# Sampling a deformable convolution image by image, with one product of 512 columns for half an image

## The chip, the cores and the metric

The kernel runs on one core of a Trainium2 chip. The metric is the device time of one execution in microseconds; the median of several runs is compared. Engines: TensorE (PE, with its weight loads PEld), VectorE (DVE), ScalarE (ACT), GpSimd (POOL) and SyncE (SP), each with its own queue, in order.

## What is computed

Sixteen images of 32 channels and 32 x 32 places go through four layers, each with a normalisation of every channel of an image before it and a residual sum after it: L0, a router that sends patches to two of eight experts; L1, a modulated deformable 3x3 convolution; L2, a state-space block with a gated unit; L3, a 7x7 depthwise convolution with an MLP. The change touches L1 alone:

```python
om = _conv3x3(x, w_om, b_om)                 # offsets dy, dx and a mask for each of 9 taps
py = base_y[None] + dy
px = base_x[None] + dx
...                                          # y0, x0 = floor; fy, fx = the rest
sampled = gather_corner(y0, x0, (1 - fy) * (1 - fx)) + gather_corner(y0, x0 + 1, (1 - fy) * fx) \
        + gather_corner(y0 + 1, x0, fy * (1 - fx)) + gather_corner(y0 + 1, x0 + 1, fy * fx)
sampled = sampled * mask[:, None]
out = jnp.einsum('bckhw,ock->bohw', sampled, w.reshape(CO, C, K2))
return out + b[None, :, None, None]
```

Then a batch normalisation with given statistics and a relu.

## The kernel before

Everything is float32. Four images (GI = 4) form a step: their 4 x 32 channels lie on the 128 partitions, and 1024 places on the free axis, in two halves of 512 (HALF). There are four steps (NS = 4).

The work on one step is cut into three stages: A (L0, and of L1 the offsets, the indices `idx`, the shares `cw` of the four corners and a table in HBM in which each row holds the four corners of a place), B (the sampling of L1 and its product) and C (L2 and L3). One body of the program does A of the next step, B of this one and C of the last, so that there are five bodies after the first A: A+B, twice A+B+C, B+C, C. Within a body the order of the work is written out by hand and is the same for all engines: `order_b` gives each part of B a time t from 0 to 32, and the lists `A_PLACES` and `C_PLACES` spread the parts of A and C over the same t (the parts of l0 closely from t = 17 to 22.5; those of L2 from 3 to 17; the taps of L3 from 17.5 to 28.5). Each engine walks this order and waits at semaphores.

B has 32 samples. Sample t is one tile of 128 places (j, NT = 8 in an image) of one image (g). Before the change `j, g = divmod(t, GI)`: tile 0 of the four images, then tile 1 of the four, and so on. For a sample:

- GpSimd (`sample`, L620 to 638) issues nine gathers, one for each tap, of 128 rows of 512 bytes into `gt[:, g]`, a ring of four slots. It waits until VectorE is done with the sample four before (`smp_ready`). Through `idx_ready` it also waits for the indices.
- VectorE (`sample`, L1034 to 1045) waits for the nine gathers, multiplies by the shares (L1038), adds twice (L1039, L1044) and leaves 288 columns in `sm`.
- TensorE (`turn`, L1283 to 1289) transposes them in three blocks into bank 3; ScalarE (`turn`, L720 to 730) copies them to `st[:, g]`.
- When the four images of a tile are there (t a multiple of 4), TensorE (`dcn`, L1291 to 1299) multiplies: for each of three blocks of taps, four products of 128 columns, one for each image, each on its own 32 partitions of bank 4. The step signals `st_used`, for which ScalarE waits before it overwrites `st`.
- After four tiles, twice in a body, bank 4 is full: ScalarE (`dcn`, L732 to 738) applies batch normalisation and relu to 128 x 512, and VectorE (`dcn`, L1047 to 1052) adds the result to `X`.

A float32 product appears as two MATMUL records in the trace, a transpose as one. Near the end of a body VectorE copies the next step's indices and shares over the old ones in two parts (`swap`): tiles 0 to 6 at t = 27.9, tile 7 at t = 32. The class `Banks` (L85 to 116) counts the uses of each bank of PSUM: `vacant` waits until the use before has been read, `filled` until TensorE has written, `read` until the reader is done.

## Time and profile before

| | |
|---|---|
| median of 3 runs | 1914.44 us (1912.62 to 1920.05) |
| span of the profiled execution | 2385.4 us (nothing is recorded for it outside the span) |
| TensorE busy | 1477.8 us, 62% of the span |
| VectorE busy | 902.8 us, 38% |
| ScalarE busy | 513.5 us, 22% |
| GpSimd busy | 1200.2 us, 50% |
| mean granted TensorE clock | 0.782 of 2.4 GHz |
| DMA | 45 GB/s |

The profiled execution is 471 us longer than the median run. How to read the rows: a line Lnnn is a line of the kernel printed above. "A <- B" in idle time means that the engine stood idle before A and that B ended it. "remote" and "another core or an unknown queue" stand for a releaser that the profile can't name; this program has one core. "issue" is time in which nothing shown was waited for. Ends of matmuls are modelled from their size, their starts are recorded.

### The profile page before, as it was taken

What the parts mean: (1) busy time and instruction counts of PE and PEld (TensorE: products, weight loads), DVE (VectorE), ACT (ScalarE), POOL (GpSimd) and SP (SyncE); (2) the same over time, 40 slices, a digit from 0 to 9 for tenths busy, and PEclk for the clock granted to TensorE, in tenths of its full rate; (3) what the DMA queues carried; (4) which work ended last, traced back from release to release, by engine and by line L of the source; (5) the groups of instructions that cost most, each with busy time, mean ns of one, the idle gap of its engine ahead of it and who ended that gap; (6) DMA issues with size and microseconds to landing.
All of it is one profiled execution on the core that took longest, in us unless ns stands there. A gap on an engine that the chain in (4) does not pass through costs nothing.

```text
span 2385.4 us, 17778 instructions
## 1 busy us (share of the span) xinstructions
PE 1477.8 (62%) x5782; PEld 846.0 (35%) x5782; DVE 902.8 (38%) x1416; ACT 513.5 (22%) x823; POOL 1200.2 (50%) x1393
## 2 busy tenths in 40 slices
PE   6973323465257966774578985674339684138988
PEld 5842222353133433542244443542114231013433
DVE  3532322234242332575332333576313227441235
ACT  2220000112022223112322322112302221023343
POOL 7126675556744644565654654465664546740000
PEclk9976555677578988886678998786669886568999
DMA  4021111112121111112131111112131111111000
GB/s 169 1 56 43 41 51 39 39 34 80 52 65 35 41 29 35 38 38 76 49 74 32 41 37 33 34 47 66 51 80 32 37 32 43 53 32 44 1 0 9
DMA packets 66784, 106.71 MB, mean 45 GB/s; under 512 B 20480, under 2 KB 43904, under 8 KB 66304
## 3 DMA queue, kind: packets, MB, share of 16 engines
q0 software_dynamic: 36864, 75.57, 11.8%
q1 hardware_dynamic: 29248, 26.81, 4.0%
q10 hardware_dynamic: 576, 3.15, 0.3%
q8 instruction: 49, 0.80, 0.1%
q14 instruction: 47, 0.39, 0.1%
HBM read 83.16 MB, written 13.89 MB: 41 GB/s over the span
## 4 chain that ended last, share of the span: by engine, by line
PE 35%; another core or an unknown queue 28%; issue 14%; DVE 9%; ACT 5%; POOL 3%; DMA 1%; DVEq 0%; SPq 0%; ACTq 0%; POOLq 0%
PE bank L1326 9%; PE bank L1311 8%; PE bank L1226 4%; POOL gt L635 3%; PE bank L1357 3%; PE bank L1236 2%; DVE gt L1038 2%; DVE rb L1117 2%; PE bank L1331 2%; PE bank L1266 2%; PE bank L1344 1%; PE bank L1288 1%; PE bank L1385 1%; DVE gt L1039 1%
## 5 line engine op out<-in xcount | busy, mean ns | idle before, releaser
L635 POOL DMA_INDIRECT gt<-corner_table,idx x1152 | 1147.6, 996 | 920.0 <-DVE sm L1044 490.9
L1226 PE MATMUL bank<-xp,w_sb 128*128 128x256 f32 x1024 | 310.4, 452 | 119.1 <-issue 50.9
L1326 PE MATMUL bank<-yg,wts 128*128 128x512 f32 x512 | 257.3, 647 | 46.9 <-ACT tg L758 38.1
L1226 PEld LDWEIGHTS bank<-xp,w_sb 128*128 128x128 f32 x1024 | 221.5, 229 | 179.1 <-issue 66.2
L1311 PE MATMUL bank<-u,wk 128*128 128x512 f32 x512 | 240.9, 620 | 9.0 <-DMA u<-sqb 9.0
L941 DVE SCALAR_TENSOR_TENSOR he<-he,bank 128x512 f32<-128x512 f32 x128 | 87.7, 685 | 399.2 <-ACT he L692 194.1
L1236 PE MATMUL bank<-w_sb,he 128*128 128x128 f32 x1024 | 159.5, 301 | 115.5 <-issue 101.8
L1357 PE MATMUL bank<-xp,musq 128*128 128x512 f32 x212 | 131.0, 765 | 145.5 <-issue 82.4
L1236 PEld LDWEIGHTS bank<-w_sb,he 128*128 128x128 f32 x1024 | 154.8, 216 | 129.8 <-issue 120.6
L1288 PE MATMUL bank<-cst,sm 128*128 128x128 f32 x384 | 82.5, 330 | 189.2 <-DVE sm L1044 84.5
L1038 DVE TENSOR_TENSOR gt<-gt,cw 128x1152 f32<-128x1152 f32 x128 | 173.2, 1353 | 52.9 <-DMA gt<-corner_table,idx 35.4
L1067 DVE SCALAR_TENSOR_TENSOR tg<-tg,ae 128x512 f32<-128x512 f32 x64 | 44.4, 693 | 360.3 <-ACT ae L762 281.0
L692 ACT ACTIVATE he<-bank 128x512 f32<-128x512 f32 x128 | 76.3, 596 | 454.0 <-remote 281.7
L1326 PEld LDWEIGHTS bank<-yg,wts 128*128 128x128 f32 x512 | 103.9, 209 | 178.9 <-issue 133.0
L1117 DVE SCALAR_TENSOR_TENSOR rb<-xp,par,rb 128x1024 f32<-128x1024 f32 x135 | 167.3, 1284 | 0.1
L730 ACT ACTIVATE st<-bank 128x384 f32<-128x384 f32 x128 | 62.1, 485 | 451.2 <-remote 268.0
L1311 PEld LDWEIGHTS bank<-u,wk 128*128 128x128 f32 x512 | 98.3, 198 | 121.2 <-issue 111.3
L1288 PEld LDWEIGHTS bank<-cst,sm 128*128 128x128 f32 x384 | 53.9, 167 | 243.6 <-issue 138.7
L1357 PEld LDWEIGHTS bank<-xp,musq 128*128 128x128 f32 x212 | 46.6, 236 | 200.4 <-issue 131.7
L1297 PE MATMUL bank<-st,wts 128*32 128x128 f32 x768 | 38.7, 354 | 120.1 <-ACT st L730 66.7
L954 DVE SCALAR_TENSOR_TENSOR acc<-bank,gate,acc 128x128 f32<-128x128 f32 x224 | 68.0, 345 | 105.4 <-remote 87.8
L1039 DVE TENSOR_TENSOR gt<-gt 128x576 f32<-128x576 f32 x128 | 97.0, 758 | 4.4
(185 smaller groups left out, 1258.2 us busy)
## 6 DMA issues: line engine op xcount, KB each, us to landing
gt<-corner_table,idx POOLq DMA_INDIRECT x1152
corner_table<-tb SPq DMA_DIRECT2D x45, 256.0 KB, 5.6
u<-sqb SPq DMA_DIRECT2D x64, 128.0 KB
w_sb<-w ACTq DMA_DIRECT2D x2, 1024.0 KB, 9.2
out<-X SPq DMA_DIRECT2D x8, 256.0 KB
X<-x SPq DMA_DIRECT2D x1, 1536.0 KB, 18.8
wts<-weights SPq DMA_DIRECT2D x1, 1446.0 KB, 15.3
w_sb<-w ACTq DMA_DIRECT2D x2, 512.0 KB, 12.1
```

The costliest lines, as they stand in the source:

```text
L635: pool.indirect_dma_start(gt[:, g, k].rearrange("p a c -> p (a c)"), None, table, bass.IndirectOffsetOnAxis(ap=idx[:, j, g * KK + k:g * KK ...
L692: act.activation(he[:, u % 2], psum[0][:, :], ACT.Tanh, scale=0.5).then_inc(free[0], 1)
L941: stt(out=he[:, u % 2], in0=he[:, u % 2], scalar=1.0, in1=psum[1][:, :], op0=ALU.add, op1=ALU.mult).then_inc(free[1], 1)
L1038: ch.then(tt(rows, rows, share.unsqueeze(2).to_broadcast([P, 4 * KK, C]), ALU.mult))
L1039: ch.then(tt(gt[:, g, :, 0:2], gt[:, g, :, 0:2], gt[:, g, :, 2:4], ALU.add))
L1117: op = stt(out=y, in0=win, scalar=weight, in1=y, op0=ALU.mult, op1=ALU.add)
L1226: op = mm(psum[b][:, h * TOK:(h + 1) * TOK], w1_sb[:, e, first + h], xp[:, g], start=True, stop=True)
L1236: op = mm(psum[2][:, t * D0:(t + 1) * D0], he[:, u % 2, h * TOK + t * P:h * TOK + (t + 1) * P], w2_sb[:, e, h], start=h == 0, stop=h == 1)
L1288: op = pe.transpose(psum[3][:, k * P:(k + 1) * P], sm[:, t % 2, k * P:(k + 1) * P], ident)
L1311: op = mm(o[:, :], wk[:, t, d], u4[:, g, at:at + HALF], start=t == 0, stop=t == JJ - 1 and n > 0)
L1326: op = mm(psum[B2.bank(name)][:, :], w_glu[:, k, col + d * P:col + (d + 1) * P], yg[:, c % 2, k], start=k == 0, stop=k == NB2 - 1)
L1357: op = mm(psum[B2.bank(("tap", n))][:, :], diag[:, i % DRING], xp3_v[:, y0:y0 + H // 2, t % K7:t % K7 + W], start=i == 0, stop=i == many - 1)
```

## The change

The order of the 32 samples becomes `g, j = divmod(t, NT)`: all eight tiles of image 0, then those of image 1, and so on. Slots of `gt` are taken in turn, `t % GRING`, four as before. Four tiles in a row of one image (half an image) are turned into one buffer `st` of 3 blocks x 512 columns, and `dcn(m)`, m = 0 to 7, multiplies them in one product of 512 columns for each block, three in all, onto the 32 partitions of this image in bank 4. After each, ScalarE's relu and VectorE's add run on the 32 partitions of this image, eight times in a body. Bank 4 is used eight times in a body instead of twice, and `st_used` goes: its part is taken by the signal of the full bank. `swap` copies images 0 to 2 first and image 3 last.

```diff
 def plan_b():
-    plan = []
-    for half in range(2):
-        plan.append((("dcn", half), 4))
-        plan += [(("sampled", half * 4 + j, g), 3) for j in range(4) for g in range(GI)]
-    return plan
+    return [(("dcn", m), 4) for m in range(2 * GI)] + [(("sampled", t), 3) for t in range(NT * GI)]
...
-        if t and t % GI == 0:
-            parts.append((t, "dcn", t // GI - 1))
+        if t and t % NJ == 0:
+            parts.append((t, "dcn", t // NJ - 1))
...
-        gt = sb("gt", [P, GI, KK, 4, C])
+        gt = sb("gt", [P, GRING, KK, 4, C])
-        st = sb("st", [P, GI, 3 * P])
+        st = sb("st", [P, 3, HALF])
...
             def sample(s, t):   # GpSimd
-                j, g = divmod(t, GI)
-                if j in (0, NT - 1) and g == 0:
-                    pool.wait_ge(S["idx_ready"], s * 2 + 1 + j // (NT - 1))
+                g, j = divmod(t, NT)
+                if g in (0, GI - 1) and j == 0:
+                    pool.wait_ge(S["idx_ready"], s * 2 + 1 + g // (GI - 1))
...
             def turn(s, t):     # ScalarE
-                j, g = divmod(t, GI)
-                B1.filled(act, s, ("sampled", j, g))
-                if g == 0:
-                    if j % 4:
-                        act.wait_ge(S["st_used"], s * 6 + j // 4 * 3 + j % 4)
-                    elif j:
-                        B1.filled(act, s, ("dcn", 0))
+                m, j = divmod(t, NJ)
+                B1.filled(act, s, ("sampled", t))
+                if j == 0:
+                    if m:
+                        B1.filled(act, s, ("dcn", m - 1))
                     else:
                         B1.last_step_filled(act, s, 4)
-                act.activation(st[:, g], psum[3][:, 0:3 * P], ACT.Copy).then_inc(free[3], 1)
+                act.activation(st[:, :, j * P:(j + 1) * P], psum[3][:, 0:3 * P].rearrange("p (k n) -> p k n", k=3),
+                               ACT.Copy).then_inc(free[3], 1)
-            def dcn(s, j):
-                if j % 4 == 3:
-                    n = j // 4
-                    B1.filled(act, s, ("dcn", n))
-                    act.wait_ge(S["x1_added"], FROM + s * 2 + n)
-                    act.activation(r1[:, :], psum[4][:, :], ACT.Relu, bias=bi1[:, :], scale=sc1[:, :])\
-                       .then_inc(free[4], 1)
+            def dcn(s, m):
+                image = slice(m // 2 * C, (m // 2 + 1) * C)
+                B1.filled(act, s, ("dcn", m))
+                act.wait_ge(S["x1_added"], FROM + s * 2 * GI + m)
+                act.activation(r1[image, :], psum[4][image, :], ACT.Relu, bias=bi1[image, :], scale=sc1[image, :])\
+                   .then_inc(free[4], 1)
...
             def swap(s, last):  # VectorE
-                j = slice(NT - 1, NT) if last else slice(0, NT - 1)
+                k = slice((GI - 1) * KK, NK) if last else slice(0, (GI - 1) * KK)
...
-            def dcn(s, j):
-                if j % 4 == 3:
-                    n = j // 4
-                    B1.read(dve, s, ("dcn", n))
-                    xh = X[:, bass.ds(s, 1), n * HALF:(n + 1) * HALF].rearrange("p o n -> p (o n)")
-                    tt(xh, xh, r1[:, :], ALU.add).then_inc(S["x1_added"], 1)
+            def dcn(s, m):
+                g, n = divmod(m, 2)
+                image = slice(g * C, (g + 1) * C)
+                B1.read(dve, s, ("dcn", m))
+                xh = X[image, bass.ds(s, 1), n * HALF:(n + 1) * HALF].rearrange("p o n -> p (o n)")
+                tt(xh, xh, r1[image, :], ALU.add).then_inc(S["x1_added"], 1)
...
-            def dcn(s, j):      # TensorE
-                if j % 4 == 0:
-                    B1.vacant(pe, s, ("dcn", j // 4))
-                B1.read(pe, s, ("sampled", j, GI - 1))
+            def dcn(s, m):
+                g = m // 2
+                B1.vacant(pe, s, ("dcn", m))
+                B1.read(pe, s, ("sampled", (m + 1) * NJ - 1))
                 for k in range(3):
-                    for g in range(GI):
-                        op = mm(psum[4][g * C:(g + 1) * C, j % 4 * P:(j % 4 + 1) * P], w_dcn[:, k],
-                                st[:, g, k * P:(k + 1) * P], start=k == 0, stop=k == 2)
-                op.then_inc(full[4] if j % 4 == 3 else S["st_used"], 1)
+                    op = mm(psum[4][g * C:(g + 1) * C, :], w_dcn[:, k], st[:, k], start=k == 0, stop=k == 2)
+                op.then_inc(full[4], 1)
```

## Rows read from the trace of the kernel before

**Rows 1.** The page: the chain that ended last, shares of the span by engine.

```profile
PE 35%; another core or an unknown queue 28%; issue 14%; DVE 9%; ACT 5%; POOL 3%; DMA 1%; DVEq 0%; SPq 0%; ACTq 0%; POOLq 0%
```

**Rows 2.** Timeline, 925 to 950: start us, busy us, engine, line, operation, count [idle before, releaser].

```profile
934.92 0.59 PEld L1297 LDWEIGHTS bank<-st,wts 128*32 128x32 f32 x24 [1.79 <-issue]
934.92 0.86 PE L1297 MATMUL bank<-st,wts 128*32 128x128 f32 x24 [1.55 <-issue]
...
935.72 1.99 PE L1226 MATMUL bank<-xp,w_sb 128*128 128x256 f32 x8
...
943.01 0.78 ACT L737 ACTIVATE r<-bank,bi,sc 128x512 f32<-128x512 f32 x1 [8.13 <-remote]
```

**Rows 3.** Groups by line: shapes, count | busy us, mean ns | idle before, releasers.

```profile
L730 ACT ACTIVATE st<-bank 128x384 f32<-128x384 f32 x128 | 62.1, 485 | 451.2 <-remote 268.0 <-issue 96.3 <-PE bank L1288 86.8
```

**Rows 4.** Windows by stage: span; PE, PEld, DVE, ACT, POOL busy us; clock, DMA share, GB/s.

```profile
0.00:159.60 159.60, 123.84 (x678) 100.03 (x682) 68.50 (x174) 37.85 (x63) 52.65 (x242) 0.95 0.23 78
159.60:668.00 508.40, 205.59 (x988) 153.44 (x980) 147.49 (x272) 53.48 (x93) 318.62 (x324) 0.62 0.17 47
668.00:1196.00 528.00, 360.14 (x1422) 206.17 (x1423) 224.17 (x346) 126.97 (x203) 289.40 (x288) 0.82 0.17 46
1196.00:1722.00 526.00, 358.56 (x1411) 203.18 (x1410) 224.74 (x347) 124.67 (x200) 289.99 (x289) 0.82 0.17 46
1722.00:2161.00 439.00, 232.78 (x772) 101.38 (x772) 164.90 (x193) 90.48 (x146) 249.59 (x252) 0.74 0.17 44
2161.00:2385.00 224.00, 196.90 (x520) 81.80 (x520) 72.97 (x87) 80.02 (x121) 0.00 (x0) 0.93 0.05 12
```

**Rows 5.** Gathers: line L635 (ns min/median/max, first and last start us); two of the timeline.

```profile
L635 POOL DMA_INDIRECT gt<-corner_table,idx x1152: 938/944/2158, 159.6 to 2134.3; - x192
...
203.52 0.94 POOL L635 DMA_INDIRECT gt<-corner_table,idx  x1 [0.30 <-issue]
204.77 0.94 POOL L635 DMA_INDIRECT gt<-corner_table,idx  x1 [0.30 <-issue]
```

**Rows 6.** Groups by line: the gathers, the relu and one form of the add.

```profile
L635 POOL DMA_INDIRECT gt<-corner_table,idx x1152 | 1147.6, 996 | 920.0 <-DVE sm L1044 490.9 <-issue 429.1
...
L737 ACT ACTIVATE r<-bank,bi,sc 128x512 f32<-128x512 f32 x8 | 6.2, 777 | 59.9 <-remote 57.3 <-PE bank L1297 2.6
...
L1052 DVE TENSOR_TENSOR X<-X,r 128x512 f32<-128x512 f32 x4 | 2.8, 692 | 57.7 <-ACT r L737 57.7
```

**Rows 7.** Windows within the second body of B: samples 3 to 17, then 18 to 23.

```profile
707.40:974.90 267.50, 199.14 (x727) 103.62 (x726) 82.15 (x126) 69.56 (x108) 140.64 (x144) 0.88 0.13 36
974.90:1055.30 80.40, 59.80 (x294) 45.27 (x294) 54.05 (x86) 12.63 (x24) 43.99 (x43) 0.86 0.13 35
```

**Rows 8.** Timeline: a dcn product at 803, and one at 863 with what follows.

```profile
803.48 1.51 PE L1297 MATMUL bank<-st,wts 128*32 128x128 f32 x24 [3.22 <-ACT st L730]
...
863.24 0.86 PE L1297 MATMUL bank<-st,wts 128*32 128x128 f32 x24 [2.30 <-issue]
...
864.03 8.83 PE L1311 MATMUL bank<-u,wk 128*128 128x512 f32 x16
```

**Rows 9.** Timeline: products of 512 columns, full width and on 32 columns of the array.

```profile
851.86 3.60 PE L1326 MATMUL bank<-yg,wts 128*128 128x512 f32 x8
...
929.25 1.93 PE L1344 MATMUL bank<-sqb,cst 128*32 128x512 f32 x16
```

**Rows 10.** Timeline, 1001 to 1030: TensorE and VectorE at t = 20.

```profile
1002.57 0.86 PE L1297 MATMUL bank<-st,wts 128*32 128x128 f32 x24 [0.58 <-ACT st L730]
...
1003.36 1.99 PE L1226 MATMUL bank<-xp,w_sb 128*128 128x256 f32 x8
1003.42 1.35 DVE L1038 TENSOR_TENSOR gt<-gt,cw 128x1152 f32<-128x1152 f32 x1
```

**Rows 11.** Timeline, 2152 to 2172: the last relu of L1.

```profile
2159.75 0.78 ACT L737 ACTIVATE r<-bank,bi,sc 128x512 f32<-128x512 f32 x1 [0.98 <-PE bank L1297]
```

More of the change, by code:

```diff
@@ L31 @@
 NT = HW // P
+NJ = HALF // P
+GRING = 4
 DM = 256
@@ L413, in build @@
             xn0_ready max_ready exp_ready
-            xpad_ready om_ready mask_ready idx_ready smp_ready st_used x1_added
+            xpad_ready om_ready mask_ready idx_ready smp_ready x1_added
             u_ready glu_done sq_ready ln2_ready rstd2_ready x2_added
@@ L420, in build @@
         u_in = [sem(f"u_in{g}") for g in range(GI)]
-        gathered = [sem(f"gathered{g}") for g in range(GI)]
+        gathered = [sem(f"gathered{i}") for i in range(GRING)]
         block = ctx.enter_context(nc.Block())
@@ L629, in sample @@
                         pool.wait_ge(table_out[i], FROM + (s + 1) * 16 * len(range(i, TQ, TRING)))
-                if not isinstance(s, int) or s or t >= GI:
-                    pool.wait_ge(S["smp_ready"], FROM + s * NT * GI + t - GI + 1)
+                if not isinstance(s, int) or s or t >= GRING:
+                    pool.wait_ge(S["smp_ready"], FROM + s * NT * GI + t - GRING + 1)
                 hold(pool)
@@ L635, in sample @@
                     pool.indirect_dma_start(
-                        gt[:, g, k].rearrange("p a c -> p (a c)"), None, table,
+                        gt[:, t % GRING, k].rearrange("p a c -> p (a c)"), None, table,
                         bass.IndirectOffsetOnAxis(ap=idx[:, j, g * KK + k:g * KK + k + 1], axis=0),
-                    ).then_inc(gathered[g], 16)
+                    ).then_inc(gathered[t % GRING], 16)
             run(pool, dict(sample=sample))
@@ L1033, in sample @@
             def sample(s, t):
-                j, g = divmod(t, GI)
-                dve.wait_ge(gathered[g], (s * NT + j + 1) * 16 * KK)
-                rows = gt[:, g].rearrange("p k a c -> p (k a) c")
+                g, j = divmod(t, NT)
+                i = t % GRING
+                dve.wait_ge(gathered[i], (s * (NT * GI // GRING) + t // GRING + 1) * 16 * KK)
+                rows = gt[:, i].rearrange("p k a c -> p (k a) c")
                 share = cw[:, j, g * KK:(g + 1) * KK].rearrange("p k a -> p (k a)")
@@ L1038, in sample @@
                 ch.then(tt(rows, rows, share.unsqueeze(2).to_broadcast([P, 4 * KK, C]), ALU.mult))
-                ch.then(tt(gt[:, g, :, 0:2], gt[:, g, :, 0:2], gt[:, g, :, 2:4], ALU.add))
+                ch.then(tt(gt[:, i, :, 0:2], gt[:, i, :, 0:2], gt[:, i, :, 2:4], ALU.add))
                 if t >= 2:
-                    B1.filled(dve, s, ("sampled", (t - 2) // GI, (t - 2) % GI))
+                    B1.filled(dve, s, ("sampled", t - 2))
                 else:
                     B1.last_step_filled(dve, s, 3)
-                tt(sm[:, t % 2, 0:KK * C].rearrange("p (k c) -> p k c", k=KK), gt[:, g, :, 0], gt[:, g, :, 1],
+                tt(sm[:, t % 2, 0:KK * C].rearrange("p (k c) -> p k c", k=KK), gt[:, i, :, 0], gt[:, i, :, 1],
@@ L1054, in l2_head @@
             def l2_head(s):
[L1055 removed]
+                dve.wait_ge(S["x1_added"], FROM + (s + 1) * 2 * GI)
                 hold(dve)
```

8 lines of the change are left out of this document (3 added, 5 removed).

## The prediction

> **What bounds the kernel now.** I read the profile in this order: the chain that ended last, the stages, GpSimd's gathers, and then single products.
>
> The chain view puts 28% of the span down to a releaser that it can't name [rows 1]. That is 668 us, more than the 471 us by which the profiled execution (span 2385.4 us; nothing outside the span is recorded for it) is longer than the median run, 1914.4 us. So this profile holds waits that the timed runs can't all hold. One product shows what they look like. The 24 matmul records of the dcn step at 934.92 are over after 0.86 us, at 935.8, and the eight of l0 that follow are issued at once. But ScalarE's relu, which waits for the dcn step alone, starts only at 943.01, after 8.13 us of "remote" [rows 2]. TensorE had done the work, and word of it came 7 us late, after 48 records (24 weight loads, 24 matmuls) in under a microsecond. ScalarE's copy to `st` lost 268.0 us to the same releaser [rows 3]. I take it that the recording delays TensorE's signals behind dense bursts of small instructions.
>
> The Trainium skill ("NOTIFIC — the notification-queue block", section 7.1) says that the block which writes profile records pushes back on its producers rather than lose a record inside. The trace agrees in kind, but no row proves it. Nothing below needs it.
>
> The stages [rows 4]: 159.6 us until the first gather; four stages with B in them, of 508, 528, 526 and 439 us; 224 us of C alone. Within a stage GpSimd issues 32 x 9 gathers. Undisturbed, they start 1.25 us apart (203.52 to 204.77) [rows 5], so 32 samples take 32 x 9 x 1.25 = 360 us and four stages 1440 us. The last gather starts at 2134.3, some 26 us before the last B is over. Hence a floor set by the gathers: 159.6 + 1440 + 26 + 224 = 1850 us. The median is 65 us over it. So in a timed run GpSimd issues nearly without a break, and the 490.9 us that it waited for VectorE in the profile [rows 6] must largely be the late signals. Where do the 65 us go? TensorE is busy for 206 and 233 us in the first and the fourth of these stages, but for 360 us in each of the middle two [rows 4], which is as long as the gathers take. There it isn't spread evenly: from sample 3 to 17 TensorE is busy for 199.1 us at a granted clock of 0.88, against 15 x 11.25 = 169 us of gathers; samples 18 to 23 (three to four l0 units to a sample) hold 59.8 us against 67.5 us [rows 7]. The ring of four slots lets VectorE lag by three samples, 34 us, before GpSimd stops. TensorE's excess of 30 us, with its waits, uses that up. I put the 65 us into the middle two stages, 32 us each: there, from about sample 3 to 21, whatever is added to the path is paid; in the rest it is hidden behind gathers.
>
> **The change, part by part.**
>
> Order of gathers. The same 1152 gathers of the same size, the same ring of four. `idx` and `cw` are swapped in 3/4 and 1/4 instead of 7/8 and 1/8 parts. The first swap comes after sample 27 and now covers samples 0 to 23; the second is first needed by sample 24 instead of 28, a stage later. Nobody waits longer. The copies hold the same elements. Zero, under GpSimd's own issue time.
>
> Copy to `st`. 384 elements either way, 485 ns [rows 3], now to three runs of 128. Its wait for the last dcn step takes the place of `st_used`. Zero.
>
> The product itself. Before: 24 records, 0.86 us at the full clock [rows 2]; 1.51 us at the half clock [rows 8]. It is so short because the four images write four different groups of 32 columns of the array, and their records start together; 24 records of 128 columns one after another would not fit. The same is seen with 512 columns in l2_close: 16 records on 32 columns each take 1.93 us for four images [rows 9], under 0.5 us for each four that run together, where one record alone takes as long. After: three products of 512 columns, 6 records, all for one image, so all in one column group, and in turn. A full-width record of 512 columns takes 3.60/8 = 0.45 us [rows 9]: 6 x 0.45 = 2.7 us, +1.8 us for each of 32 products (58 us of TensorE's busy time in all). At the half clock it is twice that, 5.4 against 1.5 us, +3.9 us. The bound from below is what these rows leave if the single column group were as quick as four: 0 us.
>
> Against this stands the rule of the Trainium skill ("TensorEngine Tiling (Array Packing)", "Instruction Overhead") that each matmul carries some 60 cycles beside its columns. By it 18 fewer records would give back 0.45 us of the 1.8. The row doesn't show it: the 24 records leave no room for 24 such overheads in 0.86 us.
>
> Relu and add. Both now run eight times a stage on 32 partitions instead of twice on 128. Length along a row is what they cost: 777 ns and 692 ns for 512 [rows 6]. No row shows 32 partitions by itself, so between a quarter of that and the whole; I take the whole. That adds 6 x 0.78 = 4.7 us on ScalarE and 6 x 0.69 = 4.2 us on VectorE in a stage. No row shows a table load before the relu [rows 2], so none is added.
>
> The new waits. At six more places in a stage ScalarE stands until TensorE has done the product (2.7 us), then VectorE until the relu is done, and the add comes ahead of sample t. Behind it in VectorE's queue are the three operations of sample t and then `he` of the next l0 unit, which TensorE needs for the unit after that. At 1003 us the queues are level: the product runs from 1002.57 to 1003.43, VectorE starts the sample at 1003.42, and TensorE goes on with the l0 unit at 1003.36 [rows 10]. There VectorE would start the sample after 2.7 + 0.8 + 0.7 = 4.2 us instead; I count 4.2 us for a product among dense l0 units. Between samples 3 and 17 TensorE has l2 work behind the product, such as the 8.83 us at 864.03 [rows 8], and VectorE catches up under it; there I count 1.8 us, up to the same 4.2.
>
> Sum. Products at t = 4, 8, 12 and 16 at 1.8, at t = 20 at 4.2: 11.4 us in each middle stage, 23 us. The last product stands on the path before l2_head (the relu starts at 2159.75, 0.98 us after ScalarE was free for it and right behind TensorE [rows 11]): +1.8 us. Against its own time the profiled execution gets 25 us longer by this sum, less what its late signals give back. They may give much back, since the dcn bursts shrink from 48 records to 12: I expect a profiled span of 2050 to 2350 us. The timed run has no such gift: 1914 + 25, so 1939 us. Bounds: ten products at 0 give 1914, ten at 4.2 plus 2 give 1958.
>
> **Rivals.**
>
> 1. The gathers cover it. If GpSimd sets the pace nearly everywhere, only the last product counts: 1914 + 2 to 8, about 1919 us. For it: 65 us over a floor of 1850 is little. Against it: 360 us of TensorE in each middle stage.
>
> 2. The lock-step pays everywhere. If the gathers in a timed run come faster than the profile's 1.25 us, the floor is lower, and more than 65 us lie above it. Then each of the 32 products costs 1.8 to 4.2 us: 58 to 134 us, 1972 to 2048 us. For it: the 0.30 us between two gathers may be the recording's. Against it: TensorE is busy for only 40 and 53% of the first and the fourth stage [rows 4].
>
> 3. Faster. The late signals behind dcn's bursts also occur, shorter, without the recording. The one shown cost 7 us. If a timed run has d us of it on the path at each of 32 products, and the burst of a quarter of the records leaves a quarter of it, the change gives back 32 x 0.75 x d = 24 d us. From d = 1 us it outweighs the 25 us; at d = 2.5 it gives 60 us back: 1914 + 25 - 60, about 1880 us. For it: the share of these waits in the profile. Against it: 471 us of them are known to be absent from the timed runs.
>
> 4. The four column groups don't matter: 0 us per product, 1914 us. Against it: the 0.86 us in [rows 2] and l2_close's 16 records in 1.93 us [rows 9].
>
> **How the numbers follow.** Forecast 0.50 (1926, with half of the sum covered, to 1958); gathers cover it 0.18; lock-step everywhere 0.14; faster 0.13; no cost of the product 0.05. About 0.5%, 9.6 us, is what a measurement of this kernel can tell from no change. Faster takes rival 3: 0.13. Same takes rivals 1 and 4 and a little of the forecast's lower end: 0.27. Slower: 0.60. The range reaches up into rival 2 to 1978 and down into rival 3 to 1900; that leaves out some 0.2.
>
> **What would show it.** Right: L1297's successor has 192 records instead of 768, some 0.45 us each in turn, about 2.7 us for a product; TensorE's busy time grows by 40 to 70 us; eight relus a stage of 777 ns with VectorE waiting for each; fewer "remote" waits and a shorter span. Wrong: a product under 1.5 us at the full clock (rival 4); a timed run that gets shorter together with the profile (rival 3); GpSimd's gathers unbroken through the middle stages in a profile with few late signals (rival 1).

## The result, and the profile after

The changed kernel takes 1937.3 us (median of 4 runs, 1931.57 to 1943.12), the kernel before 1913.5 us beside it: a ratio of 1.0121 (95% interval 1.0092 to 1.0151), 1.2% slower. The number forecast was 1939 us. But the reason written beside it was not what the chip did, and most of this part is about that.

The profiled execution of after took 1931.57 us, its span is 1929.6 us, and no releaser in it is unnamed. The profile before that stands ahead of the prediction had 28% of such waits [rows 1]. The unchanged kernel was therefore profiled once more (before_again, span 1909.6 us), and there they are absent as well. From here on, "before" in a comparison of traces is this second profile.

The pages of after and of before_again, in this order: busy us, share and instructions of each engine, then for after GpSimd's busy share in 40 slices, and for both the chain that ended last.

```profile
PE 1440.3 (75%) x5206; PEld 788.7 (41%) x5206; DVE 923.9 (48%) x1440; ACT 534.2 (28%) x847; POOL 1236.6 (64%) x1393
...
POOL 7305777777777777777777777777777777700000
...
POOL 30%; PE 12%; issue 10%; DVE 3%; ACT 1%; DMA 0%; POOLq 0%; SPq 0%; DVEq 0%; ACTq 0%
```

```profile
PE 1380.8 (72%) x5782; PEld 798.2 (42%) x5782; DVE 908.4 (48%) x1416; ACT 515.2 (27%) x823; POOL 1221.8 (64%) x1393
...
POOL 60%; issue 18%; PE 12%; ACT 1%; DVE 1%; DMA 1%; POOLq 0%; SPq 0%; DVEq 0%; ACTq 0%
```

TensorE has 59.5 us more to do (58 were forecast) and the chain hardly knows it: PE has 12% of it in both. GpSimd leads the chain, and in its 40 slices there is one even stretch of sevens from the first gather to the last: it never stops. That after's chain gives GpSimd 30% and not 60% is a fault of the view. Its shares sum to 56%. At 904.94 us it leaves GpSimd for a signal of VectorE that had come 0.02 us earlier, follows VectorE back from there and breaks off at 826 us. But GpSimd didn't need that signal: VectorE had been done with the sample that frees the slot since 888.0.

The stages, by windows (span; PE, PEld, DVE, ACT, POOL busy us; clock, DMA share, GB/s), first of after, then of before_again. They answer [rows 4].

```profile
540.00:936.00 396.00, 335.42 (x1271) 185.26 (x1271) 229.53 (x354) 130.47 (x207) 307.11 (x292) 0.94 0.22 62
936.00:1331.00 395.00, 338.25 (x1276) 187.45 (x1274) 228.27 (x351) 131.55 (x208) 307.52 (x288) 0.93 0.22 61
...
1706.00:1929.00 223.00, 196.08 (x520) 81.81 (x520) 73.00 (x87) 80.05 (x121) 0.00 (x0) 0.93 0.05 12
```

```profile
535.00:924.00 389.00, 325.13 (x1418) 188.43 (x1416) 225.32 (x347) 126.19 (x201) 300.62 (x291) 0.92 0.23 62
924.00:1312.00 388.00, 325.54 (x1420) 189.63 (x1420) 225.06 (x346) 126.65 (x201) 300.54 (x288) 0.91 0.23 62
...
1688.00:1909.00 221.00, 194.25 (x520) 81.24 (x520) 72.84 (x87) 79.88 (x121) 0.00 (x0) 0.94 0.05 12
```

The two middle stages are 7 us longer each. So is GpSimd's busy time in them, with the same 288 gathers a stage. TensorE grew by 10 to 13 us and has 57 us to spare.

The gathers themselves, by groups (shapes, count | busy us, mean ns | idle before, releasers), in after and in before_again, with the multiplication that follows them on VectorE. They answer [rows 6].

```profile
L633 POOL DMA_INDIRECT gt<-corner_table,idx x1152 | 1184.0, 1028 | 441.2 <-issue 441.2
L1035 DVE TENSOR_TENSOR gt<-gt,cw 128x1152 f32<-128x1152 f32 x128 | 174.3, 1362 | 235.7 <-DMA gt<-corner_table,idx 230.6 <-issue 3.9 <-DVE cw L1027 0.6
```

```profile
L635 POOL DMA_INDIRECT gt<-corner_table,idx x1152 | 1169.1, 1015 | 441.4 <-issue 441.4
L1038 DVE TENSOR_TENSOR gt<-gt,cw 128x1152 f32<-128x1152 f32 x128 | 175.0, 1367 | 401.1 <-DMA gt<-corner_table,idx 401.0
```

Here are the two findings that the rest has to explain. GpSimd's whole idle time before gathers is "issue": 90 us ahead of the first one and 0.30 us ahead of each other; not once does it wait for VectorE. And the mean gather takes 1028 ns instead of 1015: 1152 x 13 ns = 15 us, on an engine that has no idle time to take it from. The other row says that VectorE waits for the gathers much less, 230.6 instead of 401.0 us: after the change it is late more often.

One line's own view gives minimum, median and maximum, after first, then before_again (the second row: who waited for it, us, times).

```profile
L633 POOL DMA_INDIRECT gt<-corner_table,idx x1152: 940/944/2707, 157.5 to 1691.3; - x192
  DVE gt L1035: 230.6, 52
```

```profile
L635 POOL DMA_INDIRECT gt<-corner_table,idx x1152: 940/944/2124, 158.0 to 1677.0; - x192
  DVE gt L1038: 401.0, 81
```

The median gather takes 944 ns in both, as undisturbed ones do [rows 5]. All the excess is in a minority that is stretched, up to 2.7 us. If every gather took 0.944 us, GpSimd would be done 96.5 us earlier in after, 81.7 us earlier in before_again (busy time less 1152 x 0.944). So the span divides into four parts:

| us | before_again | after | difference |
|---|---|---|---|
| until the first gather | 158.0 | 157.5 | -0.5 |
| first gather's start to last gather's end | 1519.9 | 1534.8 | +14.9 |
| of it, stretched gathers' excess | 81.7 | 96.5 | +14.8 |
| last gather to the end of the last add to X | 10.1 | 14.0 | +3.9 |
| the rest (C alone) | 221.5 | 223.3 | +1.8 |
| span | 1909.6 | 1929.6 | +20.0 |

The excess, stage by stage: 8.9, 27.2, 28.7 and 16.8 us before, 10.5, 31.7, 36.3 and 18.0 after. A second profile of after (span 1935.4) has 103.6 us of excess and the same 14.0 and 223.3; where the stretched gathers fall differs somewhat between executions.

### The profile page after: what moved, and what is told of

Same layout as the page of the kernel before. It is cut to its first block, busy times and chain, and to the rows that moved or that the text cites. A ratio compares the mean times of both kernels' runs of the same rounds, so it can differ in the third digit from the quotient of the medians.

```text
span 1929.6 us, 16760 instructions
## 1 busy us (share of the span) xinstructions
PE 1440.3 (75%) x5206; PEld 788.7 (41%) x5206; DVE 923.9 (48%) x1440; ACT 534.2 (28%) x847; POOL 1236.6 (64%) x1393
## 4 chain that ended last, share of the span: by engine, by line
POOL 30%; PE 12%; issue 10%; DVE 3%; ACT 1%; DMA 0%; POOLq 0%; SPq 0%; DVEq 0%; ACTq 0%
POOL gt L633 30%; PE bank L1305 3%; PE bank L1320 3%; PE bank L1351 2%; PE bank L1379 1%; PE bank L1263 1%; DVE rb L1114 1%; PE bank L1325 1%; PE bank L1338 1%; PE bank L1292 1%; DVE gt L1035 0%; PE bank L1363 0%; DVE gt L1036 0%; DVE bst L883 0%; PE bank L1386 0%
## 5 line engine op out<-in xcount | busy, mean ns | idle before, releaser
L633 POOL DMA_INDIRECT gt<-corner_table,idx x1152 | 1184.0, 1028 | 441.2 <-issue 441.2
L1223 PE MATMUL bank<-xp,w_sb 128*128 128x256 f32 x1024 | 268.1, 406 | 40.6 <-DVE he L937 31.6
L1035 DVE TENSOR_TENSOR gt<-gt,cw 128x1152 f32<-128x1152 f32 x128 | 174.3, 1362 | 235.7 <-DMA gt<-corner_table,idx 230.6
L1223 PEld LDWEIGHTS bank<-xp,w_sb 128*128 128x128 f32 x1024 | 197.5, 204 | 92.6 <-DVE he L937 39.3
L1320 PE MATMUL bank<-yg,wts 128*128 128x512 f32 x512 | 231.4, 595 | 0.0
L1351 PE MATMUL bank<-xp,musq 128*128 128x512 f32 x212 | 130.3, 762 | 41.3 <-ACT musq L786 32.8
L1305 PEld LDWEIGHTS bank<-u,wk 128*128 128x128 f32 x512 | 96.5, 195 | 120.6 <-issue 110.2
L1233 PEld LDWEIGHTS bank<-w_sb,he 128*128 128x128 f32 x1024 | 141.0, 200 | 10.4 <-issue 2.0
L1233 PE MATMUL bank<-w_sb,he 128*128 128x128 f32 x1024 | 141.3, 283 | 2.2 <-DVE acc L950 2.2
L1320 PEld LDWEIGHTS bank<-yg,wts 128*128 128x128 f32 x512 | 95.5, 191 | 114.1 <-issue 113.9
L937 DVE SCALAR_TENSOR_TENSOR he<-he,bank 128x512 f32<-128x512 f32 x128 | 87.6, 685 | 103.6 <-PE bank L1223 96.8
L1292 PE MATMUL bank<-st,wts 128*32 128x512 f32 x192 | 111.4, 727 | 25.4 <-ACT st L726 25.4
L1049 DVE TENSOR_TENSOR X<-X,r 32x512 f32<-32x512 f32 (+1 forms) x32 | 22.1, 691 | 216.9 <-ACT r L733 216.9
L744 ACT ACTIVATE yg<-bank,cb 128x512 f32<-128x512 f32 x64 | 44.0, 687 | 166.9 <-PE bank L1308 101.6
## 6 DMA issues: line engine op xcount, KB each, us to landing
wts<-weights SPq DMA_DIRECT2D x1, 1446.0 KB, 14.8
```

Source lines behind the costliest of these rows:

```text
L633: pool.indirect_dma_start(gt[:, t % GRING, k].rearrange("p a c -> p (a c)"), None, table, bass.IndirectOffsetOnAxis(ap=idx[:, j, g * KK + ...
L937: stt(out=he[:, u % 2], in0=he[:, u % 2], scalar=1.0, in1=psum[1][:, :], op0=ALU.add, op1=ALU.mult).then_inc(free[1], 1)
L1035: ch.then(tt(rows, rows, share.unsqueeze(2).to_broadcast([P, 4 * KK, C]), ALU.mult))
L1223: op = mm(psum[b][:, h * TOK:(h + 1) * TOK], w1_sb[:, e, first + h], xp[:, g], start=True, stop=True)
L1233: op = mm(psum[2][:, t * D0:(t + 1) * D0], he[:, u % 2, h * TOK + t * P:h * TOK + (t + 1) * P], w2_sb[:, e, h], start=h == 0, stop=h == 1)
L1292: op = mm(psum[4][g * C:(g + 1) * C, :], w_dcn[:, k], st[:, k], start=k == 0, stop=k == 2)
```

## What stretches a gather

The same place of the order, t = 16 in the first of the two middle stages, in the timelines of after and of before_again (start us, busy us, engine, line, operation [idle before, releaser]).

```profile
743.87 2.76 PE L1292 MATMUL bank<-st,wts 128*32 128x512 f32 x6 [0.58 <-ACT st L726]
...
746.56 0.94 POOL L633 DMA_INDIRECT gt<-corner_table,idx  x1 [0.30 <-issue]
...
746.75 0.77 ACT L733 ACTIVATE r<-bank,bi,sc 32x512 f32<-32x512 f32 x1 [2.93 <-PE bank L1292]
747.67 0.68 DVE L1049 TENSOR_TENSOR X<-X,r 32x512 f32 x1 [8.47 <-ACT r L733]
...
747.81 1.37 POOL L633 DMA_INDIRECT gt<-corner_table,idx  x1 [0.30 <-issue]
...
748.38 1.36 DVE L1035 TENSOR_TENSOR gt<-gt,cw 128x1152 f32<-128x1152 f32 x1
...
755.93 1.35 DVE L1035 TENSOR_TENSOR gt<-gt,cw 128x1152 f32<-128x1152 f32 x1
755.98 2.11 POOL L633 DMA_INDIRECT gt<-corner_table,idx  x1 [0.30 <-issue]
```

```profile
740.28 0.86 PE L1297 MATMUL bank<-st,wts 128*32 128x128 f32 x24 [0.58 <-ACT st L730]
...
741.22 0.78 ACT L737 ACTIVATE r<-bank,bi,sc 128x512 f32<-128x512 f32 x1 [0.98 <-PE bank L1297]
742.13 0.69 DVE L1052 TENSOR_TENSOR X<-X,r 128x512 f32 x1 [8.22 <-ACT r L737]
...
742.52 1.12 POOL L635 DMA_INDIRECT gt<-corner_table,idx  x1 [0.30 <-issue]
742.74 1.35 DVE L1038 TENSOR_TENSOR gt<-gt,cw 128x1152 f32<-128x1152 f32 x1
```

In after the product takes 2.76 us instead of 0.86, the relu and the add follow it, and VectorE reaches the multiplication only at 748.38. GpSimd goes on meanwhile. But its gather at 747.81 begins while the add of 747.67 is running, 0.54 us before this ends, and takes 0.43 us longer than 0.94. In before_again the gather at 742.52 begins 0.30 us before the add of 742.13 ends, and takes 0.18 us longer. The gather at 755.98 begins with 1.30 us of the multiplication of 755.93 still to run, and takes 1.17 us longer. Each time it is what was left of VectorE's operation, less some 0.13 us.

All gathers of the two traces, compared with the operation of VectorE that was running when each began, give a rule:

- 564 gathers of before_again began while VectorE was idle. Their excess sums to nothing (0.0 us). The whole 81.7 us lie in the 588 that began during one of its operations. In after 573 have nothing and 579 have the 96.5 us.
- 145 gathers of before_again began during the multiplication alone. In 124 of them the multiplication was ahead by 0.05 us or more, and each of the 124 is longer by what was left of the multiplication less 0.13 us, to within 0.01 us (or by nothing, where less than that was left). The other 21 began at most 0.04 us behind it: all went free, and the multiplication took 1.39 to 1.43 us instead of 1.36. In after it is 119 and 10, with the same result.
- Of the 92 that began during an operation with an operand in PSUM (`bank`), 90 have no excess, the other two 0.26 us each.

A gather can be held by two operations in turn. The longest one of after began in an add and was held until the multiplication behind it was through:

```profile
983.24 0.68 DVE L1049 TENSOR_TENSOR X<-X,r 32x512 f32 x1 [12.29 <-ACT r L733]
...
983.30 2.71 POOL L633 DMA_INDIRECT gt<-corner_table,idx  x1 [0.30 <-issue]
...
983.85 1.34 DVE L1035 TENSOR_TENSOR gt<-gt,cw 128x1152 f32<-128x1152 f32 x1
```

The excess by the operation that was running when the gather began, in us:

| | before_again | after | after_again | before_all_three (see below) |
|---|---|---|---|---|
| the sample's multiplication | 40.0 | 51.8 | 60.2 | 52.7 |
| the sample's last add | 10.3 | 10.1 | 10.2 | 10.0 |
| taps of L3 | 17.7 | 17.6 | 17.6 | 18.7 |
| adds behind relus of L1 | 1.1 | 5.7 | 3.9 | 13.6 |
| all others | 12.6 | 11.3 | 11.7 | 14.8 |
| all | 81.7 | 96.5 | 103.6 | 109.8 |

So the change costs in two ways: its own adds hold some gathers, 3 to 5 us more, and the multiplication holds more than before, by 12 to 20 us.

The second has to do with when VectorE starts. When it stands waiting for a sample, its start is tied to the landing of the last gather, and so to GpSimd's rhythm: 44 of the 128 multiplications of before_again begin within 0.15 us after a gather, and so are nearly over when the next one begins. When VectorE comes late (here: over 1.75 us after the end of the sample's last gather), it starts at any point of that rhythm, and the more of it is left at the next gather, the more that costs. In before_again 55 samples are late, and the gathers that begin in their three operations gain 30.4 us, 0.55 for each sample; the other 73 samples gain 0.27 each. In after 77 are late, at 0.62 us each (48.1 us in all); in the middle stages 59 of 64, before 45. Of the samples right behind a product, 23 of 32 are late, before 10. In the second profile of after it is 78 samples and 50.4 us.

The Trainium skill ("SBUF — State Buffer", "Who interferes with whom") says that an instruction of VectorE with two inputs in SBUF contends with a GpSimd instruction that reads SBUF, and that the order of issue decides who is held up. The trace agrees: a gather, which reads its indices `idx` from SBUF, waits for the rest of the multiplication if it is second, and at most 0.04 us behind it the multiplication is the one that is delayed. The same section infers that a tensor_tensor doesn't hold up the writing of descriptors. Whether it is the reading of the indices or the writing of descriptors that waits here, no run shows.

## Experiments

Two theories stood against each other. The prediction's: time is lost on the path through TensorE, ScalarE and VectorE, because GpSimd has to stop for a late VectorE. The other, formed from the profile of after: GpSimd always goes on, and what is late costs only through the gathers that VectorE's operations stretch, and at the very end.

**The kernel before, again.** No edit.

> The kernel before, unchanged, for a second profile. Theory A (the path, as predicted): GpSimd waits for VectorE for some 30 us in each of the two middle stages, and the span without late signals is about 1912 us. Theory B (the gathers): GpSimd never waits for VectorE; the span of about 1912 us is 158 us ahead of the first gather, 1152 gathers in a row at a mean of about 1.01 us each plus 0.30 us between two, and 240 us behind the last. If the span is again near 2385 us, the late signals belong to this program under the recording, and neither is decided.

1911.4 us, span 1909.6 us, no unnamed releaser, though each tile's dcn step still has 48 records in under a microsecond. The late signals in [rows 1 to 3] belonged to one execution, and not to these bursts. Nothing in the runs shows what caused them.

**One column group.** In the kernel before, the images' products come one after another on one group of 32 columns of the array:

```diff
-                for k in range(3):
-                    for g in range(GI):
-                        op = mm(psum[4][g * C:(g + 1) * C, j % 4 * P:(j % 4 + 1) * P], w_dcn[:, k],
+                for g in range(GI):
+                    for k in range(3):
+                        op = mm(psum[4][j % 4 * C:(j % 4 + 1) * C, g * P:(g + 1) * P], w_dcn[:, k],
```

> The kernel before with the twelve products of a dcn step on one group of 32 columns instead of four, so that they run one after another (the results land at other places of the bank than they should). Same 24 records in a step, same relus and adds. Theory A (TensorE's longer product is paid in the middle stages): ten products at +1.8 us and the last one, 1914 + 20, about 1934 us. Theory B (the gathers set the pace from start to end): only the last product counts, 1914 to 1918 us. A profile with the late signals back would show that 48 records in a burst bring them, whatever the columns.

The same 768 records by groups, in this kernel and in before_again:

```profile
L1297 PE MATMUL bank<-st,wts 128*32 128x128 f32 x768 | 113.5, 317 | 24.4 <-ACT st L730 24.4
```

```profile
L1297 PE MATMUL bank<-st,wts 128*32 128x128 f32 x768 | 35.8, 333 | 24.0 <-ACT st L730 24.0
```

35.8 us became 113.5, so the groups do run beside one another before. The time: 1.001 (0.9988 to 1.0032). 78 us more on TensorE cost at most some 6 us. TensorE is not the bound, and the longer product alone is not the 1.2%. Gathers: 1017 ns in the mean; late samples, by the same measure, rise from 55 to 70, and the excess only to 83.6 us. So being late does not by itself lengthen gathers; it matters what VectorE then has running when they begin.

**Image order alone.** In the kernel before, GpSimd gathers image by image (for the indices and shares of sample t: image t // 8, tile t % 8), and `swap` copies by images; all else stays.

> The kernel before, with GpSimd's gathers (and the shares and the swap of indices with them) in the order of the kernel after; all else as before, so that the samples meet the wrong columns of the product. Theory A: 1914 us. Theory B with the order of the rows as the cause (gathers of one image in a row are slower): about 1938 us. Theory B with VectorE's work as the cause: 1914 us.

0.9978 (0.9955 to 1.0). The order of the gathers costs nothing.

**Six adds alone.** In the kernel before, on VectorE, of constants and with no wait:

```diff
+                if j % 4 != 3:
+                    tt(r1[0:C, :], wts[0:C, 0:HALF], wts[0:C, HALF:2 * HALF], ALU.add)
```

> The kernel before with six more adds of 32 x 512 on VectorE in each stage, at the places where the kernel after has them, without any wait. Theory A: under 3 us, since VectorE has time: 1914 to 1917 us. Theory B with the added work itself as the cause (a gather stands still while such an add runs): 24 x 0.69 = 17 us, about 1931 us. Theory B with the new places of the other VectorE work as the cause: under 5 us.

1.0014 (0.9992 to 1.0037). The work of the adds alone isn't it either: 14 gathers began in one of them and gained 4.5 us, but the excess in all is 83.7 us.

**All three together.** One column group, the six adds, and six relus, each behind the product, with each add behind its relu; still in the old order:

```diff
+                if j % 4 != 3:
+                    act.wait_ge(S["st_used"], s * 6 + j // 4 * 3 + j % 4 + 1)
+                    act.wait_ge(S["x1_added"], FROM + s * 2 + j // 4)
+                    act.activation(r1[C:2 * C, :], wts[0:C, 0:HALF], ACT.Relu, bias=bi1[0:C, :], scale=sc1[0:C, :])\
+                       .then_inc(S["r1_used"], 1)
...
+                if j % 4 != 3:
+                    dve.wait_ge(S["r1_used"], s * 6 + j // 4 * 3 + j % 4 + 1)
+                    tt(r1[0:C, :], wts[0:C, 0:HALF], wts[0:C, HALF:2 * HALF], ALU.add)
```

> The kernel before with what the change adds and in the old order of samples: the products one after another on one group of columns, and at six more places in a stage a relu of 32 x 512 behind the product and an add of 32 x 512 behind the relu (both on constants; the products' results land elsewhere in the bank). Theory B2 (the waits at these places shift VectorE's work): 1930 to 1940 us, the time of the kernel after. If the cause lies in the new order together with these, 1920 us or less. The parts alone gave +2 us (products) and +3 to 5 us (adds), so their sum without an interplay is about 1920 us.

1.0114 (1.0052 to 1.0177), the change's own ratio, where the products and the adds cost 0.1% each by themselves (the relus by themselves weren't tried). Chained, VectorE's queue is held until product and relu are through, and the add runs right ahead of the sample's multiplication. That this chain is the cause is argued from the table above and not tested by itself: 12 gathers that began in one of these adds gained 12.5 us, where 14 gained 4.5 us without the chain, and the multiplication's share rose from 40.0 to 52.7 us. Its gathers:

```profile
L635 POOL DMA_INDIRECT gt<-corner_table,idx x1152 | 1197.2, 1039 | 442.6 <-issue 442.6
```

GpSimd waits for nobody here either; the gathers took 1197.2 us instead of 1169.1, and the last add came 15.8 us after the last of them instead of 10.1. Together 34 of the 35 us by which the span is longer.

**Shorter adds, and later adds.** Two edits of after. First, six of the eight adds work on 8 of 512 columns:

```diff
-                xh = X[image, bass.ds(s, 1), n * HALF:(n + 1) * HALF].rearrange("p o n -> p (o n)")
-                tt(xh, xh, r1[image, :], ALU.add).then_inc(S["x1_added"], 1)
+                few = HALF if m % 4 == 3 else 8
+                xh = X[image, bass.ds(s, 1), n * HALF:n * HALF + few].rearrange("p o n -> p (o n)")
+                tt(xh, xh, r1[image, 0:few], ALU.add).then_inc(S["x1_added"], 1)
```

> The kernel after with VectorE's add on 8 of 512 columns at six of the eight places in a stage (the rest of the residual sum is left out there); product, relu and all waits as they are. Theory B1 (the added work on VectorE slows the gathers): back by most of the 17 us of the six adds, about 1920 us. Theory B2 (the six waits for TensorE and ScalarE push VectorE's later operations to places where they meet gathers): it stays near 1935 us, with about 65 gathers stretched by the multiplication of the sample.

1.0078 (1.0053 to 1.0102). Second, each add but the last comes one sample later in the order, so that sample t doesn't stand behind it:

```diff
+        if t % NJ == 1 and t > 1:
+            parts.append((t, "added", t // NJ - 1))
```

> The kernel after with each add one sample later in VectorE's order (the last excepted), so that the relu is long done and VectorE waits for nothing there; same result. Theory B2 (the waits): back to 1915 to 1922 us, and about 50 gathers stretched by the multiplication as before the change. Theory B1 (the work): no change, about 1935 us. Theory A (TensorE's longer product): no change either.

1.0065 (1.0039 to 1.0091), a miss: 1915 to 1922 us and some 50 late samples were expected, and it has 69. By the ratios both give back some of the 1.2% and neither all of it. That isn't shown: no unedited after ran beside them, the kernel before was slower there (1924.7 us) than beside after (1913.5 and 1919.5), their own medians (1939.8 and 1937.5 us) are those of after (1937.3 and 1938.5), and both intervals overlap that of after_again. Their single profiles don't separate them from after either (excess 94.0 and 110.8 us, against 96.5 and 103.6). With the narrow adds the gathers held by these adds are nearly gone (0.6 us), but the multiplication holds 54.1 us of them.

The first profile shows something else, once, in the third stage with gathers:

```profile
1261.26 0.16 DVE L1050 TENSOR_TENSOR X<-X,r 32x8 f32 x1 [17.50 <-ACT r L733]
...
1264.98 1.21 POOL L633 DMA_INDIRECT gt<-corner_table,idx  x1 [4.06 <-DVE sm L1041]
```

VectorE stood 17.5 us for one relu, and GpSimd stopped for VectorE. The wait that the prediction reckoned with exists; the last part comes back to it.

**Half the multiplication.** In the kernel before, the shares are applied to 16 of the 32 channels:

```diff
-                ch.then(tt(rows, rows, share.unsqueeze(2).to_broadcast([P, 4 * KK, C]), ALU.mult))
+                few = rows[:, :, 0:C // 2]
+                ch.then(tt(few, few, share.unsqueeze(2).to_broadcast([P, 4 * KK, C // 2]), ALU.mult))
```

> The kernel before with the multiplication by the shares on half of the channels (16 of 32 are left out), 0.7 instead of 1.35 us, 128 times. Theory B (gathers set the pace, and one that is under way when the multiplication starts is held up, 37 us in all): the stretches shrink by half or more, 1885 to 1897 us. Theory A, or gathers that are slowed by nothing: 1914 us, since VectorE waits for the gathers anyway.

0.996 (0.9938 to 0.9982): too little, a miss. The multiplication holds gathers for 17.8 us instead of 40.0. But the sample's first add, which held none before, now begins earlier and is running when gathers begin, 82 times: 19.9 us. The taps of L3 went from 17.7 to 26.6 us, the last add from 10.3 to 3.7; the total was 84.5 us. Shortening one operation of three isn't taking VectorE away. The next pair does that.

**VectorE quiet, before and after.** The three operations of a sample work on 2 of 32 channels, in both kernels alike. Here for before:

```diff
-                ch.then(tt(rows, rows, share.unsqueeze(2).to_broadcast([P, 4 * KK, C]), ALU.mult))
-                ch.then(tt(gt[:, g, :, 0:2], gt[:, g, :, 0:2], gt[:, g, :, 2:4], ALU.add))
+                few = rows[:, :, 0:2]
+                ch.then(tt(few, few, share.unsqueeze(2).to_broadcast([P, 4 * KK, 2]), ALU.mult))
+                ch.then(tt(gt[:, g, :, 0:2, 0:2], gt[:, g, :, 0:2, 0:2], gt[:, g, :, 2:4, 0:2], ALU.add))
...
-                tt(sm[:, t % 2, 0:KK * C].rearrange("p (k c) -> p k c", k=KK), gt[:, g, :, 0], gt[:, g, :, 1],
+                tt(sm[:, t % 2, 0:KK * C].rearrange("p (k c) -> p k c", k=KK)[:, :, 0:2], gt[:, g, :, 0, 0:2], gt[:, g, :, 1, 0:2],
```

> The kernel before with VectorE's three operations of a sample on 2 of 32 channels (the other channels are left out), so that they are too short to hold up a gather. Theory B: the 46 us of stretches that fall under them go, about 1867 us. Theory A (TensorE's path): about 1910 us, since TensorE's work is unchanged.

> The kernel after, cut in the same way. Theory B: the 62 us of stretches under the sample's operations go, about 1875 us, and the distance to the kernel before cut in the same way shrinks from 24 us to some 6 us (the longer product and the late start at the very end). Theory A: the distance stays at 20 us or more, since products, relus, adds and waits are all still there.

Before: 0.9772 (0.9733 to 0.9811), 1875.5 us. After: 0.9822 (0.9783 to 0.9861), 1884.4 us, against the same runs of before. Both are some 9 us above what was expected, and the distance between them is 9 us where 6 were. The gathers, before_quiet first:

```profile
L635 POOL DMA_INDIRECT gt<-corner_table,idx x1152 | 1136.1, 986 | 441.3 <-issue 441.3
```

```profile
L633 POOL DMA_INDIRECT gt<-corner_table,idx x1152 | 1130.8, 982 | 448.9 <-issue 440.4 <-DVE sm L1042 8.6
```

This pair is the strongest evidence. Nothing of GpSimd's own work was touched, and its gathers fell from 1015 and 1028 ns to 986 and 982; the kernels became 44 and 54 us faster. From before_again to before_quiet the stretch from the first gather to the last shrank by 33.0 us, and so did the excess, from 81.7 to 48.7. The distance between the two went from some 19 to 24 us to 8.9. With the sample's operations nearly gone, the change adds nothing to the gathers (48.7 and 43.4 us of excess are left, 29.3 and 27.0 of it under L3's taps). What stays is the end, 14.0 instead of 8.9 us from the last gather to the last add, and the few microseconds (8.6 by the row) that GpSimd does wait for VectorE in after_quiet.

**After, again,** as the yardstick beside them. No edit.

> The kernel after, unchanged, on the same chip as the three others: ratio to the kernel before 1.012, and in the profile some 77 of 128 samples in which VectorE comes late, against 55 before the change. It is the measure for the others of this call.

1.0109 (1.0069 to 1.0149), span 1935.4 us, mean gather 1034 ns: the change's cost repeats.

**A third of the product.** In after, one block of taps instead of three:

```diff
-                for k in range(3):
-                    op = mm(psum[4][g * C:(g + 1) * C, :], w_dcn[:, k], st[:, k], start=k == 0, stop=k == 2)
+                op = mm(psum[4][g * C:(g + 1) * C, :], w_dcn[:, 0], st[:, 0], start=True, stop=True)
```

> The kernel after with one of the three blocks of the product (two thirds are left out): 0.9 instead of 2.7 us, as long as a product before the change; relus, adds and waits as they are. If the length of the product is what makes VectorE late: late samples fall from 77 to about 65, and 6 to 12 us come back, about 1928 us. If the waits and the added operations are: under 4 us, about 1935 us.

1.0032 (1.0012 to 1.0052). With the product at about its old length, 0.8 of the 1.1% are gone (1938.5 to 1924.5 us beside after_again), though relus, adds and their waits stand. In the profile the late samples go from 77 to 68 and the end is 10.2 us again, 3.8 us of the 14; the excess of the gathers, 96.2 us in this one profile, doesn't show the rest. The profiled execution, 1928.4 us, was one of the three longest of its ten, and between profiles of one kernel the excess differs by 7 us (after and after_again), so a single one can't place 10.

## Why the prediction came out, and which step failed

- The product: 2.7 us at the full clock forecast, 2.76 measured (743.87). At the half clock 5.4 forecast; the one at 209.62, at a granted clock of 0.57, shows 4.72, and single records go up to 1062 ns. TensorE's busy time: +58 forecast, +59.5 measured. The 192 records are there:

```profile
L1292 PE MATMUL bank<-st,wts 128*32 128x512 f32 x192 | 111.4, 727 | 25.4 <-ACT st L726 25.4
```

  The Trainium skill's 60 cycles a matmul ("TensorEngine Tiling (Array Packing)", "Instruction Overhead"), by which 0.45 us a product would have come back, don't show. On one group and at the full clock, records of 128 columns start 0.110 us apart (before_one_group), records of 512 columns 0.434 us (after): four short ones take 0.01 us more than a long one. Sixty cycles for each of the three more would be 0.075 us, an estimate from the page's figure at 2.4 GHz. That one group of columns was as quick as four (rival 4) is refuted by before_one_group.

- Relu and add on 32 partitions, between a quarter and the whole: the whole was taken, and it was right, 770 and 692 ns:

```profile
L733 ACT ACTIVATE r<-bank,bi,sc 32x512 f32<-32x512 f32 x32 | 24.6, 770 | 117.0 <-PE bank L1292 117.0
...
L1049 DVE TENSOR_TENSOR X<-X,r 32x512 f32 x16 | 11.1, 692 | 104.2 <-ACT r L733 104.2
```

- Order of gathers, copy to `st`, `swap`: nothing was forecast, and before_image_order shows 0.9978 (0.9955 to 1.0).

- The last product, +1.8 us on the path ahead of l2_head: the timeline of after at the end shows it.

```profile
1702.01 2.73 PE L1292 MATMUL bank<-st,wts 128*32 128x512 f32 x6 [0.88 <-ACT st L726]
...
1704.79 0.77 ACT L733 ACTIVATE r<-bank,bi,sc 32x512 f32<-32x512 f32 x1 [2.92 <-PE bank L1292]
```

  From the last gather to the last add it is 3.9 us more, not 1.8: 1.9 of them the product, the other 2.0 because the last sample itself starts later.

- **The step that failed is where the 65 us were put.** "I put the 65 us into the middle two stages ... there, from about sample 3 to 21, whatever is added to the path is paid": GpSimd was to stop for a late VectorE. In before_again and in both profiles of after it doesn't stop once. The floor of 1850 us was too low in one term and too high in another: the gathers take 1520 us from first to last, not 1440, because 81.7 us of stretched ones come on top, and from their end it is 10 us, not 26. The 65 us were, net, GpSimd's own stretched gathers, visible in [rows 6] as a mean of 996 ns beside a median of 944 in [rows 5], which the prediction passed over. TensorE's "excess of 30 us" in [rows 7] meant nothing.

- How near that step came to being right, the slack tells: the time from VectorE's being done with the sample four before to GpSimd's next use of its slot. In before_again it is never under 15 us. The change eats it at one place above all, t = 24, which the prediction left to be hidden by the gathers. There the product stands in TensorE's queue behind the 36 records of A's offsets, and VectorE's add, and with it sample 24, behind the product:

```profile
829.58 15.70 PE L1263 MATMUL bank<-xpad,wts 128*108 128x512 f32 x36 [1.09 <-DVE xpad L977]
...
854.03 0.68 DVE L1049 TENSOR_TENSOR X<-X,r 32x512 f32 x1 [15.79 <-ACT r L733]
```

  At sample 28 of the two middle stages the slack falls from 32.5 and 32.8 us in before_again to 9.9 and 9.9 in after, 8.6 and 3.6 in after_again, and with the narrow adds to 6.0 and nothing. VectorE stood 217 us in all ahead of after's 32 adds, 6.8 us each, more than the 1.8 to 4.2 that were reckoned for a product, and in these profiles GpSimd never had to stop for it. Whether it does in some of the timed runs isn't shown.

- So the sign that was named for rival 1, gathers unbroken through the middle stages in a profile with few late signals, is what came. Rival 1 had the pacing right and the price wrong (1919 us), because in it the gathers were of a fixed length. So the forecast came out by luck: 25 us against 24 measured is a coincidence of size between "4.2 us in front of VectorE, paid" and "gathers stretched by 15 us, end later by 4". Of its ten products in the middle stages the runs show only that late samples are there.

- The late signals: put down to the recording behind dense bursts, with a span of 2050 to 2350 us for after and a gift from the shorter bursts. Wrong: before_again has the same bursts and a span of 1909.6 us. Rival 3, which rested on them, falls with it. The rule quoted beside it (the Trainium skill, "NOTIFIC — the notification-queue block", section 7.1) is neither shown nor refuted by any run.

- Rival 2, lock-step everywhere: refuted by the 0.30 us before each gather. That they are the recording's isn't shown: the profiled execution, with them in it, took 1931.57 us, no more than the other runs.

Open: how the 15 us divide among product, relus and adds. The shorter product gave back most of the cost, yet the long one alone cost 0.1%. Open too why before's first profile had its late signals. The 1.8 us in C alone need no cause: over all profiles but that first one it is 220.9 to 224.1 us.

## What to carry to other kernels

When one engine sets the pace without idle time, compare the mean duration of its commonest instruction with the median: the difference is what others do to it, and it can be the largest item that the chain of waits doesn't name. Then look at what the other engines were running at the moment when each long one began; an overlap alone misleads. Work that is added "under the cover" of such an engine isn't free if it has another engine busy when its instructions begin; price it by what is left of that operation, and test it by making the suspected neighbour small. And where the profiled execution is much longer than the timed ones, take a second profile before anything is built on its waits.

## What the chip showed that was not expected

- A gather of 128 rows takes 0.944 us of GpSimd by itself and up to 2.7 us when it begins during operations of VectorE; in the kernels with the sample's whole work that is 82 to 111 us of 1910 to 1945, and 44 us were got back by making three operations of VectorE small.
- It depends on the moment at which the gather begins: it is held until VectorE's operation ends, less 0.13 us (124 of 124 beside the multiplication), goes free if it is at most 0.04 us behind (21 of 21), and isn't held by operations with an operand in PSUM (90 of 92).
- Parts that cost 0.1% each (before_one_group, before_six_adds) cost 1.1% once chained by waits, together with six relus that weren't tried alone.
- On one group of 32 columns of the array, float32 records of 128 columns start 0.110 us apart and records of 512 columns 0.434 us, so cutting a product in four cost 0.01 us.
